# Two attention layers on one core: outputs of two turns in one bank, keys rotated earlier, and the shift product first

**Profile.** The page is one execution under the profiler, slowest core; times in us unless marked ns, Lnnn a source line. Parts: engine busy times, 40 slices in busy tenths (PEclk is TensorE's granted clock), DMA queues, the critical chain, the costliest instruction groups (busy, mean ns, idle before and its releaser), DMA issues.

```text
span 3136.4 us, 70494 instructions
## 1 busy us (share of the span) xinstructions
PE 3034.4 (97%) x30424; PEld 1487.2 (47%) x30424; DVE 2279.0 (73%) x2555; ACT 1395.3 (44%) x1497; POOL 534.5 (17%) x349
## 2 busy tenths in 40 slices
PE   7999999999999999999999999999999999999998
PEld 4444445554444444555444444455534444445553
DVE  4777776787677777678667777768866777776867
ACT  3333333566433333356643333346563333334565
POOL 1000003460100001345010000125401000013540
PEclk9999999999999999999999999999999999999999
DMA  3010100111110101010120000102112010000001
GB/s 118 21 27 22 27 22 20 60 28 39 50 49 26 27 22 27 16 60 25 42 75 25 22 27 22 29 15 62 28 36 79 22 26 22 24 26 20 22 17 39
DMA packets 176395, 107.11 MB, mean 34 GB/s; under 512 B 79452, under 2 KB 145116, under 8 KB 176088
## 3 DMA queue, kind: packets, MB, share of 16 engines
q1 hardware_dynamic: 176088, 102.59, 11.7%
HBM read 93.12 MB, written 9.42 MB: 33 GB/s over the span
## 4 chain that ended last, share of the span: by engine, by line
PE 83%; DVE 9%; issue 3%; DMA 2%; ACT 2%; SPq 0%; POOL 0%; DVEq 0%; ACTq 0%
PE o_acc L728 20%; PE scores L716 18%; PE work L755 12%; PE work L749 12%; PE work L800 9%; PE work L675 5%; DVE acc L909 4%; PE work L787 3%; DVE tile_max L891 1%; PE work L781 1%; PE scores L709 1%; ACT probs L836 1%; DVE resid L993 1%; PE work L791 1%; DVE stats L926 1%
## 5 line engine op out<-in xcount | busy, mean ns | idle before, releaser
L836 ACT ACTIVATE probs<-scores 128x1024 f32<-128x1024 f32 (+1 forms) x744 | 934.3, 1291 | 450.8 <-PE scores L716 434.1
L891 DVE TENSOR_REDUCE tile_max<-work 128x2 f32<-128x1024 f32 x500 | 611.9, 1224 | 430.9 <-PE work L675 425.2
L909 DVE TENSOR_TENSOR acc<-acc,probs 128x1024 f32<-128x1024 f32 (+1 forms) x544 | 859.7, 1580 | 29.6 <-ACT probs L836 6.9
L728 PE MATMUL o_acc<-probs,v_tok 128*64 128x512 f32 (+1 forms) x4096 | 771.7, 606 | 0.0
L800 PE MATMUL work<-wo,o_sum 128*32 128x512 f32 (+1 forms) x2088 | 396.0, 596 | 30.0 <-issue 18.4
L716 PE MATMUL scores<-q_high,k_high 64*128 64x512 f32 (+1 forms) x1952 | 369.7, 491 | 0.8 <-ACT probs L836 0.8
L1036 POOL CAST neg_max<-neg 128x8 bf16<-128x8 f32 x64 | 20.2, 315 | 1843.5 <-DVE neg L896 1843.5
L728 PEld LDWEIGHTS o_acc<-probs,v_tok 128*64 128x64 f32 (+1 forms) x4096 | 165.0, 122 | 326.9 <-issue 318.3
L993 DVE TENSOR_TENSOR resid<-work,resid 128x512 f32<-128x512 f32 x384 | 261.2, 685 | 71.5 <-PE work L800 71.4
L716 PE MATMUL scores<-q_low,k_high 64*128 64x512 f32 (+1 forms) x1952 | 297.3, 391 | 0.0
L716 PE MATMUL scores<-q_high,k_low 64*128 64x512 f32 (+1 forms) x1952 | 294.7, 389 | 0.0
(11 more groups left out here) (89 smaller groups left out, 2745.9 us busy)
## 6 DMA issues: line engine op xcount, KB each, us to landing
recip<-rows_dram SPq DMA_DIRECT2D x128, 128.0 KB, 3.0
stage<-in_x_dram SPq DMA_DIRECT2D x8, 1024.0 KB, 6.9
wq<-in_L_xattn_Wq_dram SPq DMA_DIRECT2D x32, 256.0 KB, 2.8
resid<-in_x_dram SPq DMA_DIRECT2D x8, 1024.0 KB, 5.2
wo<-in_L_xattn_Wo_dram SPq DMA_DIRECT2D x32, 256.0 KB, 2.7
recip<-rows_dram SPq DMA_DIRECT2D x124, 64.0 KB, 2.0
out_dram<-resid SPq DMA_DIRECT2D x7, 1024.0 KB, 4.2
wk<-in_L_xattn_Wk_dram SPq DMA_DIRECT2D x32, 192.0 KB, 2.5
```

The costliest lines, as they stand in the source:

```text
L728: mm = pe.matmul(o_acc[h * d:(h + 1) * d, :], v_tok[par][:, kt, h * d:(h + 1) * d], probs[:, unit_slot(t, n, kt, h // 2), h % 2, :], start ...
L836: act.activation(block_probs(t, n, kt), scores[:, 2 * (no % 2):2 * (no % 2) + g, :], ACT.Exp, scale=(1.0, float(D1) ** 0.5 / QK_SCALE ** 2 ...
L891: dve.tensor_reduce(tile_max[:, qt, :, n:n + 1], maxima_banks(e), AX.X, ALU.max, negate=True).then_inc(dve_freed, 1)
L909: dve.tensor_tensor(a, block_probs(t, n, 0) if kt == 1 else a, block_probs(t, n, kt), ALU.add).then_inc(add_ok, units)
```

**Starting point.**

| what | before |
|---|---|
| device time, median of 3 runs | 3142.0 us (3137.46 to 3144.49) |
| the profiled execution: its time, its span | 3138.32 us, 3136.4 us |
| mean granted TensorE clock | 0.996 |
| TensorE (PE) busy | 3034.4 us (97%) |
| VectorE (DVE) busy | 2279.0 us (73%) |
| ScalarE (ACT) busy | 1395.3 us (44%) |
| residual additions (resid<-work,resid) | 384, 261.2 us on VectorE |
| output products (work<-wo,o_sum) | 2088 seen, 396.0 us on TensorE |
| chain that ended last, by engine | PE 83%, DVE 9%, issue 3%, DMA 2%, ACT 2% |

**Computes.**

```python
# first layer
h = layernorm(x, gamma, beta)
Q, K, V = h @ Wq, context @ Wk, context @ Wv          # 16 heads of 64
attn = softmax(Q K^T) * 64 ** -0.5                    # the scale is behind the softmax
x = x + (attn V) @ Wo + bo
# second layer
xn = x * rsqrt(mean(x * x) + eps) * norm_w
q, k, v = xn @ wq, context @ wkv[k], context @ wkv[v] # 16 heads of 32
q, k = rotate(q), rotate(k)                           # by position
q, k = q / norm(q), k / norm(k)
attn = softmax(q k^T * sqrt(32))
out = x + (attn v) @ wout
```

**Change tried.** In each pair of turns (p even, then p odd) the two turns' output products go into one bank with one accumulation, and VectorE adds it once, in the place of the odd turn's output. The normalized results are therefore kept in four buffers, and both blocks of Wo are held until the odd turn's products are done. The second layer's first keys are projected and rotated in turns 5 and 7 of the first layer and in (6, 1), where they stood in (7, 0) and (7, 1); their transposes stand in (6, 1) in two steps. In the first layer the shift product is the first of the four and opens the bank; where a row maximum stands at the end of a step, the shift product of the next score tile goes ahead of it.

```diff
@@ layer0_beside
-            return [E("k", nx, 1) if p == 0 and b > 0 else [], E("q", nx, 1), E("T", t, 1) + E("v", nx, 0), E("v", nx, 1)]
+            return [E("k", nx, 1) if p == 0 and b > 0 else E("kr", t + 3, 0) if p == 5 else [], E("q", nx, 1), E("T", t, 1) + E("v", nx, 0), E("v", nx, 1)]
...
-            (7, 0): [[], E("kr", t8, 0), E("T", t6, 1) + E("kr", t8, 1), []],
-            (6, 1): [[], [], E("T", t7, 1) + E("kT", t8, 0, 1), E("norm_a", (b, 1), 0)],
-            (7, 1): [E("kr", t9, 0) + transposed(1, b, 0, 0, 1, 2, 3) + lead("v", t8, 0) + E("qr", t8, 0),
+            (7, 0): [[], [], E("T", t6, 1), E("kr", t8, 1)],
+            (6, 1): [[], E("kT", t8, 0), E("T", t7, 1) + E("kT", t8, 1), E("norm_a", (b, 1), 0) + E("kr", t9, 0)],
+            (7, 1): [transposed(1, b, 0, 0, 1, 2, 3) + lead("v", t8, 0) + E("qr", t8, 0),
@@ add_results
-    outs = [Entry("out", t, n * HT + i) for i in range(HT)]
+    outs = [Entry("out", t, n * HT + i) for i in range(HT)] if p % 2 else []
...
-        beside[2][:0] = outs[0:2]
+        beside[2][1:1] = outs[0:2]
...
     elif (p, n) == (7, 0):
-        beside[2][:0] = outs[0:2]
+        beside[2] += outs[0:2]
@@ make_plan
-            if TURN[t0][1] == 0 and (TURN[t0][2], n0) != (7, 0):
+            if TURN[t0][1] == 0 and TURN[t0][2] % 2 and (TURN[t0][2], n0) != (7, 0):
...
+            user = t | 1 if load == "load_o" else t
@@ on_vector
-    if any(e.kind == "out" for e in st.fill) and st.t is not None and TURN[st.t][1] == 0:
+    if st.t is not None and TURN[st.t][1] == 0:
         ahead = st.first + norm + [e for e in st.early if e.kind != "norm_o"]
@@ build
-        o_sum = [sb(f"o_sum{n}", [P, HALF]) for n in range(2)]
+        o_sum = [sb(f"o_sum{n}", [P, HALF]) for n in range(4)]
@@ tensor: scores
+            def shifted(t, n, kt):
+
+                await_scores(t, n, kt)
+                first = 2 * (UNIT_NO[t, n, kt, 0] % 2)
+                for h in range(G0):
+                    r = slice(h * D0, (h + 1) * D0)
+                    pe.matmul(scores[:, first + h, :], ones_b[r, :], shift[t % 2][r, tokens(n)], start=True, stop=False)
...
-                if l == 0:
-                    products = ((kh, qh), (kl, qh), (kh, ql), (None, shift[par]))
-                else:
-                    products = ((kh, qh), (kl, qh), (kh, ql))
+                products = ((kh, qh), (kl, qh), (kh, ql))
@@ tensor: out
-                    for r in columns(e):
-                        mm = pe.matmul(w[r, :], o_sum[buffer_of(e.t, n)][:, part(e.i % HT, r)], wo[par][:, :], start=True, stop=True)
+                    for i in range(2):
+                        for r in columns(e):
+                            mm = pe.matmul(w[r, :], o_sum[o_buffer_of(e.t - 1 + i, n)][:, part(e.i % HT, r)], wo[i][:, :],
+                                           start=(i == 0), stop=(i == 1))
@@ tensor: walk through the plan
+            def scores_of(st, opened):
+
+                for i, kt in enumerate(st.kts):
+                    if TURN[st.t][1] == 0 and not (i == 0 and opened):
+                        shifted(st.t, st.n, kt)
+                    scored(st.t, st.n, kt)
...
+                opened = bool(st.rest) and next_scored is not None and next_scored.t is not None and TURN[next_scored.t][1] == 0
+                if opened:
+                    shifted(next_scored.t, next_scored.n, next_scored.kts[0])
+                for e in st.rest:
+                    rowmax(e)
```

More of the change, by code:

```diff
@@ L252, in make_plan @@
         for t in range(N_TURNS - 2):
-            st = [st for st in steps if any(e.kind in kinds and e.t == t for e in st.fill)][-1]
-            at = [n for n, e in enumerate(st.fill) if e.kind in kinds and e.t == t][-1]
+            user = t | 1 if load == "load_o" else t
+            st = [st for st in steps if any(e.kind in kinds and e.t == user for e in st.fill)][-1]
+            at = [n for n, e in enumerate(st.fill) if e.kind in kinds and e.t == user][-1]
             st.fill.insert(at + 1, Entry(load, t + 2))
@@ L350, in buffer_of, with o_buffer_of @@
     return HALF_NO[t, n] % 2
+def o_buffer_of(t, n):
+    return HALF_NO[t, n] % 4
 def by_units(t, n):
@@ L563, in load_weights @@
                 if t >= 2:
-                    sp.wait_ge(work_full, max(e.full for e in ITEM.values() if e.t == t - 2 and e.kind in kinds))
+                    user = (t - 2) | 1 if n == "o" else t - 2
+                    sp.wait_ge(work_full, max(e.full for e in ITEM.values() if e.t == user and e.kind in kinds))
                 if n == "o":
@@ L677, in rowmax, with await_scores @@
                 mm.then_inc(work_full, 1)
-            def scored(t, n, kt):
-                par, l = t % 2, TURN[t][1]
+            def await_scores(t, n, kt):
+                l = TURN[t][1]
                 if kt == 0:
@@ L690, in scored @@
                     wait_freed(pe, ITEM["k" if l == 0 else "kT", t, 1])
-                kh, kl, qh, ql = high["k", par], low["k", par], high["q", par], low["q", par]
                 if (t, n, kt) == (0, 0, 0):
@@ L696, in scored @@
                     pe.wait_ge(exp_ok, units[-1] - 1)
+            def shifted(t, n, kt):
[4 more added lines that the diff above has]
+                    pe.matmul(scores[:, first + h, :], ones_b[r, :], shift[t % 2][r, tokens(n)], start=True, stop=False)
+            def scored(t, n, kt):
+                par, l = t % 2, TURN[t][1]
+                kh, kl, qh, ql = high["k", par], low["k", par], high["q", par], low["q", par]
+                units = [UNIT_NO[t, n, kt, u] for u in range(UNITS_OF[t])]
                 first = 2 * (units[0] % 2)
                 g, d = HEADS_OF[t], WIDTH_OF[t]
-                if l == 0:
-                    products = ((kh, qh), (kl, qh), (kh, ql), (None, shift[par]))
-                else:
-                    products = ((kh, qh), (kl, qh), (kh, ql))
+                products = ((kh, qh), (kl, qh), (kh, ql))
+                if l == 1:
+                    await_scores(t, n, kt)
                 if by_units(t, n):
@@ L714, in scored @@
                         r = slice(h * d, (h + 1) * d)
-                        k_rows = ones_b[r, :] if kk is None else kk[r, tile(kt)]
-                        mm = pe.matmul(scores[:, first + h, :], k_rows, qq[r, tokens(n)], start=(i == 0), stop=(i == len(products) - 1))
+                        mm = pe.matmul(scores[:, first + h, :], kk[r, tile(kt)], qq[r, tokens(n)],
+                                       start=(l == 1 and i == 0), stop=(i == len(products) - 1))
                         if i == len(products) - 1 and h % 2 == 1:
@@ L797, in entry @@
                         pe.wait_ge(o_norm_ok, half_no(e.t, n))
-                        pe.wait_ge(w_in["o", par], 16 * (e.t // 2 + 1))
-                    for r in columns(e):
-                        mm = pe.matmul(w[r, :], o_sum[buffer_of(e.t, n)][:, part(e.i % HT, r)], wo[par][:, :], start=True, stop=True)
+                        for i in range(2):
+                            pe.wait_ge(w_in["o", i], 16 * (e.t // 2 + 1))
+                    for i in range(2):
+                        for r in columns(e):
+                            mm = pe.matmul(w[r, :], o_sum[o_buffer_of(e.t - 1 + i, n)][:, part(e.i % HT, r)], wo[i][:, :],
+                                           start=(i == 0), stop=(i == 1))
                 elif e.kind == "ct":
@@ L811, in entry @@
                 mm.then_inc(work_full, 1)
+            def scores_of(st, opened):
[3 more added lines that the diff above has]
+                    scored(st.t, st.n, kt)
             pe.wait_ge(ident_in, 16)
             pe.wait_ge(consts_ok, 1)
-            run(rowmax, scored, attend, entry)
+            opened = False
+            for at, st in enumerate(PLAN):
+                after = PLAN[at + 1] if at + 1 < len(PLAN) else None
+                next_scored = PLAN[at + 2] if at + 2 < len(PLAN) else None
+                if after is not None and not st.late:
+                    scores_of(after, opened)
+                for e in st.first:
+                    rowmax(e)
+                for e in st.early:
+                    entry(e)
+                for kt in st.kts:
+                    attend(st.t, st.n, kt)
+                for e in st.fill:
+                    (rowmax if e.kind == "R" else entry)(e)
+                opened = bool(st.rest) and next_scored is not None and next_scored.t is not None and TURN[next_scored.t][1] == 0
+                if opened:
+                    shifted(next_scored.t, next_scored.n, next_scored.kts[0])
+                for e in st.rest:
+                    rowmax(e)
+                if after is not None and st.late:
+                    scores_of(after, False)
         @block.scalar
@@ L841, in attended @@
                     act.wait_ge(av_ok, block_no(t, n, kt))
-                    act.activation(o_sum[buffer_of(t, n)][:, :], o_acc[:, :], ACT.Copy).then_inc(o_copied, 1)
```

(7 more changed lines are left out.)

**Forecast.** The prediction took TensorE to bound the kernel, with room on VectorE. Shorter weight loads, fewer waits, the layer change and the end summed to 3142 - 20 - 18 + 8 + 2 = 3114 us, range 3084 to 3144.

**After the run.** The edit saved 1.6% of the run time.

The changed kernel takes 3088.45 us (median of 4 runs, 3087.06 to 3094.67), against 3141.21 us before in the same comparison: a ratio of 0.9841, 95% interval 0.9826 to 0.9855, or 53 us less. The profiled execution's span went from 3136.4 to 3085.5 us.

What follows compares the result with a forecast made beforehand.

Steps and rivals of the forecast that it cites:

- The short weight load at the switch: First-layer steps, switching from projections to scores: opening with the shift hides the longer load, 0.08 us in 256 steps, about 20 us.
- Fewer waits on VectorE: TensorE's waits for maximum reductions (18.2 us) and residual additions (7.5 + 7.6 us): half to two thirds go, some 18 us.
- the layer change: Boundary of the layers: next turn's rotation on VectorE ahead of the normalization, two turns' outputs landing at once; 8 us lost.
- The end: End of the program: four outputs of twice the length, about 2 us more.
- The rival: Boundary chain grows 8 us a batch at a lower clock, weight loads already hidden: 3158 us; chance of slower 0.14.

**Why the time fell inside the range, and which step missed.**

The prediction was 3114 us, from 3084 to 3144, with "faster" at 0.72. The time was 3088.45 us: faster, inside the range and near its lower end. The forecast gain was 28 us, the measured one 53, so the time is in the range because the range was wide. Some 21 us of the 25 between lie in merged outputs and moved keys: their three terms (fewer waits, moved keys with two turns' outputs at once, the longer end) made a gain of 8 us, and 29 us were measured.

**The main cause, outright.** Two things make the 53 us. With the shift product put first alone, the kernel took 3117.7 us: 23 us. The other 29 us come from merged outputs and moved keys together, on the way to the second layer, that is in the last six halves of the first layer, (5, 0) to (7, 1), named by turn and half. There TensorE's idle time fell from 32.5 to 10.7 us (four batches), and its clock no longer fell. From the kernel with the shift first alone to the changed one, this stretch went from 758.6 to 725.8 us: 23.8 us less idle time, and 9.0 us less busy time while its granted clock rose from 0.99 to 1.00. With either of the two undone alone, it was idle there for 30.5 us (keys back, 3119.8 us) or 31.3 us (outputs unmerged, 3109.2 us).

**The short weight load at the switch: right, its size a little small.** I said that each first-layer step exposes a weight load where it goes from full-height to half-height products, and that the shift's bf16 load is shorter; 0.08 us in 256 steps, 20 us. Measured were 0.107 us a step in the eight halves from (1, 0) to (4, 1), where TensorE is never idle (245.39 us with the shift last, 242.0 with it first, 32 steps). Undoing it in the changed kernel cost 25 us. With a product of fp32r weights put into the same place ahead of the row maximum, the kernel took 3112.6 us and the eight halves 245.3 us, so the bf16 product is the cause and not the cover for a wait. That it is by its load follows from the lengths, 0.19 us against 0.10 for two; no run tried the load apart from the bf16 moving operand.

**Fewer waits on VectorE: the sum right, the reason half.** I said that the opened shift and the missing additions would remove some 18 us of the 33.3 us of waits for maximum reductions and residual additions. They fell by 19.9 us. The additions did their part: the two waits for them fell from 15.1 to 2.0 us, and are 16.7 us with the outputs unmerged and all else changed. The opened shift did not: with it alone the wait for maximum reductions is 21.3 us (18.2 before), and with the keys in their old places and all else changed 22.7 us, instead of 11.4: the moved keys removed it. And of the 131 us of additions taken from VectorE, the steady stretch shows nothing: 242.0 us with them and without them.

**The step that failed: the layer change.** I charged 8 us for moved keys and outputs that land at once, because the next turn's rotation now stands on VectorE between the row statistics and the normalization that the transposes wait for. That wait exists, but it is 0.8 us a batch (3.1 us in all), and it replaced one of 2.0 us a batch for a rotation ahead of the transposes (7.9 us in all). The outputs of two turns cost nothing that shows there either: VectorE's work in (6, 1) fell from 23.88 to 21.32 us. The sign was wrong: putting the keys back cost 31 us. What I had not weighed is where TensorE has work. In the second batch of the kernel before, (6, 1) held 152 TensorE instructions and stood idle for 3.95 of its 31.97 us at a granted clock of 0.89, while (5, 0) and (5, 1) were full. The moved keys give (6, 1) more work (200 instructions without merging, 192 with it), but take it from (7, 0), which falls from 30.21 to 24.83 us of TensorE work when outputs stay unmerged; TensorE then waits 2.2 us a batch for residual additions on the way. Merging fills that hole: it delays the even turns' outputs from (5, 0) and (5, 1) into (6, 0) and (7, 0), which grow from 27.95 and 24.83 us without it to 31.13 and 28.23 us. The delay needs the merging: with the outputs delayed and not merged, the kernel took 3154.1 us, with 56 us of TensorE waits for residual additions (2.0 us in the changed kernel). Nor does VectorE's time for the additions explain it: cut to 32 of 512 columns in the old place they brought 3106.6 us, 3 us less than at full length. Delayed and cut together took the way to the second layer from 188.1 to 184.5 us a batch; the rest, to 181.4 us, lies in what this kernel still has and the merged one has not: a second bank, a second signal, the rest of the addition, and the wait of one addition for the other. How much each of these is was not tried.

**The end.** I charged 2 us for doubled outputs behind the last result. From the last copy to the end it is 12.4 us before and 15.2 us after, so 2.8 us.

**The rival.** I gave the way to the other side as a boundary chain that grows by 8 us a batch, with weight loads that are hidden already. Neither came: the way to the second layer became 9 to 12 us shorter in each batch, and the shift first alone won 23 us.

**What to carry to other kernels.**

Where an engine is full in one stretch and waits in the next, look at where its work stands before looking at what another engine could save: the same output products were worth nothing in full halves and much in poor ones. Two changes that fill the same hole can each be worth almost nothing alone and all of it together, so undo each and do each alone before their gains are added. At a switch between shapes of products, try the one with the shortest weight load first (here the bf16 one), and measure from start to start: the busy share of 97% did not move.

**What the runs showed of the hardware.**

A weight load of two half-height tiles took 0.10 us in bf16 and 0.19 us in fp32r, and behind a switch of shape a step that opened with fp32r instead of bf16 took 0.107 us longer, where TensorE's busy time had no gap at all.

The same idle time cost differently from batch to batch. These are (6, 1) and (7, 1) of the kernel before in the third batch; those of the second stand above:

```profile
2035.22:2064.18 28.96, 25.00 (x152) 10.62 (x150) 23.89 (x26) 10.79 (x14) 5.12 (x5) 1.00 0.05 10
2064.18:2101.86 37.68, 35.70 (x382) 24.45 (x380) 19.92 (x42) 14.95 (x19) 13.21 (x8) 0.95 0.08 19
```

In both batches (6, 1) is idle for about 3.95 us. In the second batch the granted clock falls within it (0.89 on average: at 1.2 GHz for a part, at 2.4 GHz for the rest), and its 152 instructions are busy for 28.02 instead of 25.00 us. In the third the fall comes in (7, 1), at 0.95, and costs 35.70 - 34.09 = 1.6 us. The changed kernel keeps 1.00 in these halves, and on average from (5, 0) to (7, 1) in every batch.
